# Output projection in eight pieces between the score groups, FFN input products on GpSimd, and a new order around channel 1's contexts

### What does this kernel compute?

```python
h = s4d_kernel(...)                       # (16, 256, 512)
# attention, 16 heads of 32
Xn = layernorm(h) * ln_w + ln_b
Q, K, V = split(Xn @ W_in); Q, K = rope(Q), rope(K)
ctx = softmax(Q @ K.T / sqrt(32)) @ V
h = layernorm(h + (ctx @ W_out + h))      # "second norm" below
# feed-forward, ternary weights, quantised activations
def linear_bit(x, w, g):
    u = g * x * rsqrt(mean(x * x) + 1e-8)
    scale = 127 / clip(max(abs(u)), 1e-4)
    xq = clip(round(u * scale), -128, 127) / scale
    s = mean(abs(w))
    wq = round(tanh(w / (s + 1e-8))) * arctanh(s)
    return xq @ wq.T
f = linear_bit(silu(linear_bit(h, w1, g1)) * linear_bit(h, w2, g2), w3, g3)
out = layernorm(h + f)
```

### What was edited?

In channel 1's score loop, TensorE now issues one of the eight pieces (token block t, contraction part k) of channel 0's output projection behind each score group, in place of a whole block behind groups 1 and 3. VectorE takes the residual of block 0 after the fifth maximum (j = 4), and that of block 1, the statistics and the normalisation after the copies into `QT`; the inverse of the third weight mean moves from j = 5 to j = 6. The four gain products of FFN tiles 0 and 1 go from VectorE to GpSimd, where they stand between the inverse deviation and the arctanh series. `largest` stands behind contexts 0 and 1, `scales` and `factor` behind context 1's second `largest` (they stood behind context 0), and the first rounding of the third weight behind context 2 (before: ahead of context 0). On ScalarE the first two squashes of the third weight go behind the exponentials 0 and 2. On TensorE part 0 of the last output projection goes ahead of context 3.

```diff
--- before.py
+++ after.py
@@ -876,6 +876,9 @@
                 if prev:
                     norm.inverse_deviation(pool, c - 1)
                 if c == 1:
+                    for t in range(TT):
+                        front.first_gains(pool, t, t)
+                if c == 1:
                     front.arctanh.series(pool, second)
                     front.arctanh.start(pool, third)
                     for _ in range(Arctanh.HALVINGS - 1):
@@ -961,16 +964,17 @@
             def channel(c, nxt, prev):
                 r = Ring(c)
 
-                def output(t):
-
-                    if t == 0:
+                def output(t, k):
+
+                    bank, s, m = r.of("O", t)
+                    if k == 0:
+                        pe.wait_ge(ring_free[s], m)
+                    if t == 0 and k == 0:
                         pe.wait_ge(attn.out_loaded, 16)
                         pe.wait_ge(a_ctx, 4 * c)
-                    bank, s, m = r.of("O", t)
-                    pe.wait_ge(ring_free[s], m)
-                    for k in range(KD):
-                        ins = pe.matmul(ps[:, bank, :], CT[:, k, t * P:(t + 1) * P], wo[:, k, :], start=(k == 0), stop=(k == KD - 1))
-                    ins.then_inc(ring_full[s], 1)
+                    ins = pe.matmul(ps[:, bank, :], CT[:, k, t * P:(t + 1) * P], wo[:, k, :], start=(k == 0), stop=(k == KD - 1))
+                    if k == KD - 1:
+                        ins.then_inc(ring_full[s], 1)
 
                 def last_outputs(c, ks):
 
@@ -1003,8 +1007,8 @@
                         transpose_x(Ring(-1), 1, 0)
                     if c == 0 and j == 2:
                         transpose_x(Ring(-1), 1, 1)
-                    if prev and j in (1, 3):
-                        output(j // 2)
+                    if prev:
+                        output(*divmod(j, KD))
                     if nxt and j in (3, 5, 7):
                         project_qk(r, j // 2 - 1)
 
@@ -1079,10 +1083,13 @@
                     pe.wait_ge(a_exp, 8 * c + 8)
                     stacks(r, c, 2)
                     stacks(r, c, 3)
+                if c == B - 1:
+
+                    last_outputs(c, (0,))
                 context(3)
                 if c == B - 1:
 
-                    last_outputs(c, (0, 1, 2))
+                    last_outputs(c, (1, 2))
                     front.inputs(pe, 0, 3)
                 if nxt:
                     values(V_BANK, 0)
@@ -1160,12 +1167,11 @@
                     x_out(Ring(-1), 0)
                     for i in range(weights.QUARTERS):
                         weights.squash(act, 1, i)
-                if c == 1:
-                    weights.squash(act, 2, 0)
-                    weights.squash(act, 2, 1)
                 if nxt:
                     high(c, 0)
                 exps(0)
+                if c == 1:
+                    weights.squash(act, 2, 0)
                 if nxt:
                     high_again(0)
                     high(c, 1)
@@ -1176,6 +1182,8 @@
                         act.wait_ge(norm.out, t + 1)
                         front.sum_squares(act, 0, t, t)
                 exps(2)
+                if c == 1:
+                    weights.squash(act, 2, 1)
                 if nxt:
                     high_again(1)
                 exps(3)
@@ -1268,15 +1276,16 @@
                     dve.wait_ge(a_inv, 4 * c + g + 1)
                     tt(CT[:, g, :], ps[:, bank, 0:S], cf[:, g % 2, :], ALU.mult).then_inc(a_ctx, 1)
 
+                def residual(t):
+                    bank, s, m = r.of("O", t)
+                    norm.residual(dve, c - 1, t, bank, ring_full[s], ring_free[s], m + 1)
+
                 for j in range(8):
                     row_max(j)
-                    if c == 1 and j == 5:
+                    if c == 1 and j == 6:
                         weights.invert(dve, 2)
-                    if prev and j in (1, 4):
-                        bank, s, m = r.of("O", j // 4)
-                        norm.residual(dve, c - 1, j // 4, bank, ring_full[s], ring_free[s], m + 1)
-                        if j == 4:
-                            norm.statistics(dve, c - 1)
+                    if prev and j == 4:
+                        residual(0)
                     if c == 0 and j == 1:
                         values_out(-1, 1, CTX0)
                     if c == 0 and j == 2:
@@ -1298,25 +1307,24 @@
                     weights.round(dve, 1, 0)
                     weights.round(dve, 1, 1)
                 if prev:
+                    residual(1)
+                    norm.statistics(dve, c - 1)
                     norm.normalise(dve, c - 1)
-                    dve.wait_ge(norm.out, TT * c)
-                if c == 1:
-                    for t in range(TT):
-                        front.first_gains(dve, t, t)
-
-                    weights.round(dve, 2, 0)
-                    for t in range(TT):
-                        front.largest(dve, t)
                 context_out(0)
                 if c == 1:
-                    for t in range(TT):
-                        front.scales(dve, t, t)
-                        front.factor(dve, t)
+                    front.largest(dve, 0)
                 context_out(1)
                 if c == 0:
                     weights.round(dve, 1, 2)
                     weights.round(dve, 1, 3)
+                if c == 1:
+                    front.largest(dve, 1)
+                    for t in range(TT):
+                        front.scales(dve, t, t)
+                        front.factor(dve, t)
                 context_out(2)
+                if c == 1:
+                    weights.round(dve, 2, 0)
                 if nxt:
                     values_out(c, 0, V_BANK)
                 context_out(3)
@@ -1403,10 +1411,11 @@
             pool.wait_ge(self.K["f_sc"], self.SC * (T - 1))
         pool.tensor_tensor(self.rms[T % 2][:], self.msq[T % 2][:], self.half[:], ALU.pow).then_inc(self.K["f_pow"], 1)
 
-    def first_gains(self, dve, t, T):
-
-        dve.wait_ge(self.K["f_gains"], 2 * 16)
-        self.gains(dve, 0, t, T)
+    def first_gains(self, pool, t, T):
+
+        pool.wait_ge(self.K["f_gains"], 2 * 16)
+        pool.wait_ge(self.norm.out, t + 1)
+        self.gains(pool, 0, t, T)
 
     def inputs(self, pe, T, bank=7):
```

### What did one profiled run look like?

The page is one execution under the profiler, slowest core; times in us unless marked ns, Lnnn a source line. Parts: engine busy times, 40 slices in busy tenths (PEclk is TensorE's granted clock), DMA queues, the critical chain, the costliest instruction groups (busy, mean ns, idle before and its releaser), DMA issues.

```text
span 260.4 us, 5096 instructions; the slowest of 8 cores (258.0 to 260.4 us)
## 1 busy us (share of the span) xinstructions
PE 181.7 (70%) x1972; PEld 96.3 (37%) x1972; DVE 200.7 (77%) x345; ACT 163.7 (63%) x245; POOL 154.6 (59%) x254
## 2 busy tenths in 40 slices
PE   0003037649785986999859999269599877979781
PEld 0001006527442454544425545135344433434340
DVE  3899997998664196476698865998786878898973
ACT  2895546955923059929578594276806799787630
POOL 2768986768438606724659874487730767763500
PEclk9999999797996896799999999957979999999997
DMA  4896993000049418000019966000000000010011
GB/s 110 263 350 215 302 324 110 5 3 5 3 52 313 147 20 302 0 3 0 1 24 276 243 153 196 0 1 0 3 0 0 3 0 1 0 41 2 0 71 49
DMA packets 7654, 23.38 MB, mean 90 GB/s; under 512 B 1600, under 2 KB 1728, under 8 KB 6464
## 3 DMA queue, kind: packets, MB, share of 16 engines
q1 hardware_dynamic: 7632, 23.08, 29.1%
HBM read 19.67 MB, written 1.05 MB: 80 GB/s over the span
## 4 chain that ended last, share of the span: by engine, by line
PE 35%; DVE 19%; POOL 16%; ACT 15%; issue 10%; DMA 2%; SPq 0%; POOLq 0%; DVEq 0%; ACTq 0%
PE ps L913 12%; PE ps L1759 3%; PE ps L983 3%; ACT w L147 3%; PE ps L1748 3%; PE ps L972 3%; PE ps L437 2%; DMA mats<-c_mats 2%; ACT w L454 2%; DVE w L686 1%; POOL f_u3b L1703 1%; PE ps L998 1%; DVE ps L683 1%; PE ps L232 1%; ACT QT L1132 1%
## 5 line engine op out<-in xcount | busy, mean ns | idle before, releaser
L913 PE MATMUL ps<-wi,xT 128*128 128x512 f32 x80 | 40.2, 654 | 3.2 <-DVE xT L1213 2.7
L169 ACT ACTIVATE slot<-slot,w_inv 128x2048 f32<-128x2048 f32 x12 | 23.6, 1998 | 13.6 <-DVE w_inv L165 13.5
L1759 PE MATMUL ps<-w,wi 128*128 128x512 f16 x128 | 29.0, 379 | 2.2 <-ACT f_gate L1797 1.3
L1703 POOL TENSOR_TENSOR f_u3b<-f_vb,wi 128x512 f32<-128x512 f32 x15 | 19.2, 1286 | 9.8 <-ACT f_q3b L1778 5.3
L913 PEld LDWEIGHTS ps<-wi,xT 128*128 128x128 f32 x80 | 16.2, 212 | 22.2 <-issue 18.2
L1258 DVE TENSOR_REDUCE mneg<-ps 128x4 f16<-128x1024 f32 x16 | 18.9, 1214 | 2.3 <-PE ps L998 2.3
L1154 ACT ACTIVATE PT<-ps 128x1024 f32<-128x1024 f32 x16 | 15.4, 1023 | 6.6 <-PE ps L1065 6.6
L1759 PEld LDWEIGHTS ps<-w,wi 128*128 128x128 f16 x128 | 12.2, 98 | 17.6 <-ACT f_gate L1797 1.8
L437 PE MATMUL ps<-w 128*32 128x32 f32 x512 | 12.0, 215 | 9.5 <-POOL first_of_third L581 4.6
L408 PE MATMUL ps<-va,mats 128*128 128x256 f32 x16 | 6.9, 535 | 16.6 <-DVE va L654 16.6
L437 PEld LDWEIGHTS ps<-w 128*32 128x32 f32 x512 | 11.0, 126 | 14.1 <-issue 13.0
(11 more groups left out here) (259 smaller groups left out, 554.0 us busy)
## 6 DMA issues: line engine op xcount, KB each, us to landing
slot<-L_ffn_w SPq DMA_DIRECT2D x12, 1024.0 KB, 8.7
wi<-L_attn_W_in SPq DMA_DIRECT2D x4, 768.0 KB, 9.2
f_re<-w SPq DMA_DIRECT2D x4, 288.0 KB, 2.9
f_im<-w SPq DMA_DIRECT2D x4, 288.0 KB, 3.3
wo<-L_attn_W_out SPq DMA_DIRECT2D x1, 1024.0 KB, 8.1
wi<-L_ffn_g SPq DMA_DIRECT2D x1, 1024.0 KB, 9.0
out<-X SPq DMA_DIRECT2D x4, 256.0 KB, 2.0
small<-s4d_c SPq DMA_DIRECT2D x1, 512.0 KB, 5.1
```

Source lines behind the costliest of these rows:

```text
L169: act.activation(self.piece(i), self.piece(i), ACT.Tanh, scale=self.inv[:, w:w + 1]).then_inc(self.squashed, 1)
L913: ins = pe.matmul(ps[:, bank, :], xT[:, k, tok], wi[:, k, cols], start=(k == 0), stop=(k == KD - 1))
L1703: pool.tensor_tensor(u3[:, cols], v[:, cols], g3[:, cols], ALU.mult).then_inc(K["f_u3"], 1)
L1759: ins = pe.matmul(ps[:, 2 * i + j % 2, :], qT[:, t, i, k, :], wT[:, k, 512 * j:512 * j + 512], start=(k == 0), stop=(k == KD - 1))
```

### How long did it take before?

| what | value |
| --- | --- |
| busy share of the span | PE 70%, DVE 77%, ACT 63%, POOL 59% |
| chain that ended last, by engine | PE 35%, DVE 19%, POOL 16%, ACT 15%, issue 10% |
| score maxima of channel 1 (DVE L1258) | 153.73 to 169.75 us; one takes 1.21 us |
| product of four heads' scores (PE L998) | about 0.5 to 0.6 us |
| residual and its statistics (DVE L1547, L1550) | 0.69 us each |
| statistics, then inverse deviation | 0.45 us on DVE, 0.71 us on POOL |
| mrow and QT copies after the maxima (DVE L1289, L1291) | 170.23 to 171.78 us |
| one context on DVE (L1267, L1269) | 1.76 + 0.42 us |
| arctanh series of the second weight (POOL) | 166.62 to 169.66 us |
| one arctanh halving (POOL) | 178.38 to 182.78 us; the one before it, 170.03 to 178.29 us |
| contexts out of PSUM (DVE L1269), ends | 181.5, 187.5, 189.6, 192.4 us |
| first FFN products (PE L1759) | from 198.62 us |
| first gated value (DVE L1879) | from 201.10 us |

### Faster or slower?

The edit cost 0.96% of the run time.

The changed kernel takes 267.54 us (median of 20 runs, 264.28 to 274.38), and the kernel before, run 20 times for the comparison, 264.75 us. In 8 of the 20 runs of each kernel the cores of one or both dies ran longer at a lower clock or the whole run was over 1.5% above the fastest; ratios and stage times here leave such runs and cores out, and the medians of the twelve others are 265.18 us and about 262.9 us. The ratio is 1.0096 with a 95% interval of 1.0059 to 1.0133: about 2.5 us slower, within 1% at the middle of the interval. The profiled execution took 266.68 us, with a span of 264.9 us on core 4.

The account below looks back on a forecast made before the run. Channel 1 was bounded by the maxima, then GpSimd's arctanh chain; second scores 4.1 us earlier, but the first root later and the last residual 1.1 us later, so 1 us more: 263.6 us, 8 times in 10 between 261.2 and 266.0.

Parts of the forecast that it names:

- The maxima: Channel 1's score loop: projection pieces of 0.9 us hide behind maxima of 1.21 us; second scores start about 4.1 us earlier.
- GpSimd's chain: On GpSimd: inverse deviation starts at about 169.6 us instead of 165.92; first inverse root ends at 188.8, against 183.4.
- undisturbed series and halvings: GpSimd's arctanh ahead of the inverse root: series 3.0 us, start plus two halvings 9.2 us, at 4.4 us each.
- Behind the root: Scales, context 2, a rounding and context 3 end at 196.3 us; last projection part ends near 198.5.
- the base: Times of before that the forecast was compared with, such as the last residual at 197.96 us.
- the last residual: On VectorE behind two roundings and the second quantisation, which reach 199.1 us: starts 1.1 us later than 197.96.
- first gated value: At the FFN's start: delayed, with the normalisation, by the last residual, which starts 1.1 us later than before.

Follow-up runs that it names:

- run 20: Not a run label: part of "run 20 times", said of the kernel before, unchanged, timed for the comparison; 264.75 us.
- the run in the old kernel: The kernel before with only the four gain products moved to GpSimd; end at 114.8 to 115.7 us from channel 1's first maximum.

### Why was the prediction right in mechanism and short in size?

Times count from channel 1's first maximum on the same core, where nothing else is said, and are medians of the cores.

The main cause of the slowdown is GpSimd's list. The change gives it four products of 1.27 us and starts it 3.3 us later, and the inverse root that VectorE needs for the scales stands behind them: it came at 34.46 us instead of 29.12, and VectorE waited 7.94 us for it, before 1.98. Putting the four products back on VectorE, with all else of the change kept, brought the end from 107.2 us after channel 1's first maximum down to between 103.4 and 104.6, against 105.2 before. Putting the inverse roots after the third arctanh's first halving as well (the change has them after the second) brought it to 101.7.

**The maxima.** The prediction said that projection pieces would hide behind the maxima and that the second scores would start 4.1 us earlier. Right: the last maximum ended 4.57 us earlier (11.45 for 16.02 us), the first scores behind it 13.4 us after the first maximum, before 18.1.

**GpSimd's chain.** It forecast the inverse deviation at 169.6 us in a frame where the first maximum was at 153.73, that is 15.9 us after it, and the first root's end at 188.8, that is a start near 34.5. Measured 15.49 and 34.46. The undisturbed series and halvings were right too: from 182.94 to 192.25 us on core 4 the start and two halvings took 9.3 us (9.2 forecast), with VectorE idle from about 185 us on. The forecast that contexts 0 and 1 would be out long before the root was right (they were out at 183.8 us on core 4, the root came at 192.3).

**Behind the root.** Context 3 out 42.6 us after the first maximum was forecast, 42.4 measured; the FFN products were forecast from about 44.8 and started at 45.2 to 46.1. The missing part is TensorE's clock: idle for 7.45 us on core 4, it ran at 0.50, its 1.2 GHz level, between 196 and 201 us, and four projection matmuls took 3.78 us instead of 1.94. On six cores this did not act on the end (107.15 to 107.19), since the first gated value and the second normalisation waited for VectorE's list, not for the products; on cores 0 and 2, where the products started last (46.05), the end came 0.7 us later.

**The step that failed: the base.** The prediction took the times of before, the FFN products at 198.62 us and the last residual at 197.96, from the slowest core alone (core 5), and compared its forecast with them: the last residual 1.1 us later, the whole kernel 1 us. On that core TensorE had lost its clock before the change as well. The two windows of before, cores 3 and 5, 190 to 195 us:

```profile
190.00:195.00 5.00, 5.00 (x20) 2.28 (x19) 4.06 (x4) 0.00 (x0) 0.98 (x4) 1.00 0.00 0
```

```profile
190.00:195.00 5.00, 5.00 (x12) 2.32 (x10) 4.54 (x4) 0.00 (x0) 1.07 (x5) 0.77 0.00 0
```

At a clock of 1.00 core 3 issued 20 matmuls where core 5, at 0.77, issued 12. Twelve projection matmuls took 5.42 us on core 3 and 6.54 on core 5. So the FFN products started 43.25 us after the first maximum on core 3 and on four others, and 44.89 to 44.92 on cores 0, 2 and 5; the ends were 105.0 to 105.3 and 106.7 to 106.9. After the change the common case is 107.15. Against those five cores the change costs 2.1 us, against core 5 only 0.5. The forecasts themselves were good: the last residual at 45.4 us (measured 45.2) and the first gated value at 48.5 (48.33). What was mis-sized was the term "before": on the five cores the last residual had started at 42.6 us and not at 44.2, so it came 2.6 us later and not 1.1, and 0.5 of this was made up by the end.

Over all runs this is what shows. The median core's span rose from 259.7 us (seven later runs of the kernel before) to 261.4 (twelve of the changed one), 1.7 us, and the median device time from about 262.9 to 265.2, 2.3 us where 1.0 was forecast. How much of the 2.3 comes from the moment at which the slowest core reaches channel 1 is not separated. The base of 262.66 us fits the 262.9; the last 2.4 us between 265.2 and the median of all twenty, 267.54, are no work of the change.

**What the prediction did not see.** It named one wait on GpSimd, for the inverse root. A second thing stands behind GpSimd's list, the last inverse deviation of the second norm. In the changed kernel it did not hold anything: the third arctanh, ahead of it in the list, was done at 45.76 us and its input came from VectorE at 48.5. It became the limit as soon as the first wait was gone. With the roots moved ahead of the third arctanh and the products left on GpSimd, the FFN products started 8.7 us earlier than in the changed kernel (36.55 for 45.28) and the end came only 0.6 us earlier: GpSimd reached the last inverse deviation at 48.0 us, at the end of its own list, and VectorE waited 7.48 us for it. With contexts 2 and 3 moved ahead of the scales, context 3 was out 9.8 us earlier, and the end gained 2.2. In every kernel, the end followed that second inverse deviation by 58.6 to 59.3 us. With the products back on VectorE and the roots after the first halving, where 2.44 us of the second wait were left on core 5, the end came 3.6 us before that of the old kernel. That these are 3.6 of the 4.6 us gained at the maxima is likely but not shown: VectorE waited 1.98 us for the root in the old kernel too, and moving the roots there was not run.

The Trainium skill, page "Perfetto Trace Analysis", section "Optimizing GPSIMD Operations", advises to prefer implementations on other engines where possible. The traces agree: a gain product takes 1.27 us on GpSimd and 0.65 on VectorE (two in 1.29), and here the slower engine was also the one that the others waited for.

What stays open: how much of the 2.1 us the late residual costs by itself, and what the eight pieces of the projection give alone. Only the products, the root's place and the contexts' place were moved; the residual was left where the change put it in all but the run in the old kernel.

### What carries over to other kernels?

Before moving work off a busy engine, follow the receiving engine's list to the last thing that another engine waits for, not only to the next one: here GpSimd was busy only 60% of the span and still held the others, since an inverse root stood behind 5.2 us of products and 12.5 us of tiny dependent operations. Place a short operation that others wait for ahead of long work that nobody needs yet, but not ahead of its own input, and what can run without it ahead of the wait. And take the base of a forecast from several cores, counted from a common event, since the slowest core of one profile may be in another clock than the rest.

### What did the runs show of the hardware?

The same tiny GpSimd operation changes its time with what VectorE does. With the roots moved ahead of the third arctanh, one arctanh step (a `tensor_scalar` of 128x1) took 1.64 us when it started at 190.03 us, inside VectorE's two roundings from 188.67 us (2.55 us, SBUF to SBUF); its other eight instances on that core took 0.33 us. The series of six took 2.05 to 2.07 us, and 3.93 beside VectorE's normalisation and products, when these were back on VectorE. The Trainium skill, page "SBUF — State Buffer", sections "SBUF: two separate sides" and "Who interferes with whom", has the two engines share a port pair that is an exclusive lock and not a bandwidth split, taken by VectorE's fast `tensor_scalar` between SBUF tensors and, against a GpSimd operation that reads SBUF, by one with two SBUF inputs. The traces agree: the one step stood beside roundings of that kind, the series beside products with two SBUF inputs. VectorE's reduction of an SBUF tensor and its reciprocal from PSUM did not stretch GpSimd: beside them the series took 2.07 us. So where a chain of GpSimd stands beside VectorE's work decides its length. In the kernel before, the first halving stood beside the copies, the normalisation, the products and a rounding and took 8.3 us; in the changed kernel it took 4.4, and this took 3.8 us off the later root. What was stretched in the changed kernel came further on, 2.7 to 3.0 us of the third arctanh beside the three roundings:

```profile
196.73 1.34 POOL L1620 TENSOR_SCALAR arctanh<-arctanh 128x1 f32<-128x1 f32 x1
196.80 1.22 DVE L176 TENSOR_SCALAR first_of_third<-slot 128x2048 f16<-128x2048 f32 x1
...
199.53 3.98 POOL L1630 TENSOR_SCALAR arctanh<-arctanh 128x1 f32<-128x1 f32 x6
```

TensorE's clock took different courses on cores that run the same program. Before the change, cores 1, 3, 4, 6 and 7 stood idle for 2.15 to 2.33 us ahead of context 2's product and kept a clock of 1.00 from 180 to 195 us. Cores 0, 2 and 5 had regained theirs earlier in the exponentials' stage (0.85, 0.72 and 0.63 between 175 and 180 us, where the others show 0.50 to 0.59), were done with context 1 sooner, and idled 2.79 to 3.21 us for the same event on VectorE; their clock then fell to 0.67, 0.80 and 0.89 between 185 and 190 us, and cores 2 and 5 still showed 0.86 and 0.77 in the next five. A core that was faster before the wait so came out 1.65 us slower behind it. That the longer idle stretch is what cost the clock was not tested by itself. After the change the idle stretch was 6.82 to 7.48 us, and every core fell to between 0.50 and 0.59 in one of the windows of five microseconds around the next projection part.
